# Reordering the second attention's small steps on three engines of a Trainium2 decoder kernel

### What does this kernel compute?

```python
x = _layernorm(x + attn(x))                 # 16 heads, causal mask with ALiBi
x = _layernorm(x + xattn(x, ctx, mask))     # the second attention, 16 heads of width 8
x = _layernorm(x + ffn(x))                  # one of 8 experts a token
...
# second attention
scores = jnp.einsum('bhqd,bhkd->bhqk', Q, K) * NORM
attn = jax.nn.softmax(scores + attn_mask, axis=-1)
attn = attn * attn_mask1
val = jnp.einsum('bhqk,bhkd->bhqd', attn, V).reshape(b, Q.shape[2], -1)
return val @ wo_w.T + wo_b
...
# gate of the third part
logits = x_red @ wg_n.T
gates = jax.nn.softmax(logits, axis=1)
idx = jnp.argmax(gates, axis=1)
```

### Which lines change?

On PE the value products of item `c` now follow its transposes of probabilities directly. Behind them stand the transpose of item `r`, the transpose of item `d`, the logits of `r` and the output product of `d`, in that order. On ACT the copies of the transposed probabilities come ahead of the normalisation of `r`; the copies of both small transposes (`x2T`, `valT`) come behind the exponentials of item `b`. On DVE the sums of item `b` come directly behind the values of `c`, then the gate of `r`, and the residual sum and moments of `d` come last in the step. No instruction is added, removed or changed in size.

```diff
--- before.py
+++ after.py
@@ -764,11 +764,6 @@
                     need(pe, "pos_done", q6 - 1)
                     counts(q6)
                     pe.matmul(ps[:, 7, P:P + E], tri[:, :], oh[:, q6, :], start=False, stop=True).then_inc(sem("rank_done"), 1)
-                if live(d):
-
-                    need_slot(pe, "vtm_in", d, par)
-                    need(pe, "y2_done", d - 1)
-                    pe.transpose(ps[:, 0, 0:P], vtm[:, par, :], ident[:, :]).then_inc(sem("valT_tr"), 1)
                 if live(c):
 
                     if c == 0:
@@ -784,15 +779,6 @@
                             mm.then_inc(sem("PTB_done"), 1)
                 if between:
                     between()
-                if live(r):
-
-                    need(pe, "x2_done", r)
-                    need(pe, "x2T_ev", r - 1)
-                    pe.transpose(ps[:, 1, 0:P], x2[:, r, 0:C], ident[:, :]).then_inc(sem("x2T_tr"), 1)
-                if live(d):
-
-                    need(pe, "valT_ev", d)
-                    pe.matmul(ps[:, 0, P:2 * P], valT[:, :], xwT[:, 3, :], start=True, stop=True).then_inc(sem("wo_done"), 1)
                 if live(c):
 
                     need_slot(pe, "vbd_in", c, par, 32)
@@ -806,12 +792,26 @@
                     mm.then_inc(sem("val_done"), 1)
                 if live(r):
 
+                    need(pe, "x2_done", r)
+                    need(pe, "x2T_ev", r - 1)
+                    pe.transpose(ps[:, 1, 0:P], x2[:, r, 0:C], ident[:, :]).then_inc(sem("x2T_tr"), 1)
+                if live(d):
+
+                    need_slot(pe, "vtm_in", d, par)
+                    need(pe, "y2_done", d - 1)
+                    pe.transpose(ps[:, 0, 0:P], vtm[:, par, :], ident[:, :]).then_inc(sem("valT_tr"), 1)
+                if live(r):
+
                     need(pe, "x2T_ev", r)
                     need(pe, "oh_done", r - 1)
                     need(pe, "pos_done", r - 1)
                     if r == 0:
                         pe.wait_ge(sem("wR_done"), 1)
                     pe.matmul(ps[:, 7, 0:E], x2T[:, :], wR[:, :], start=True, stop=True).then_inc(sem("logit_done"), 1)
+                if live(d):
+
+                    need(pe, "valT_ev", d)
+                    pe.matmul(ps[:, 0, P:2 * P], valT[:, :], xwT[:, 3, :], start=True, stop=True).then_inc(sem("wo_done"), 1)
 
             phase_a(ITEMS + 1, 1, between=lambda: phase_bc(1, 1))
             phase_bc(2, 0, between=lambda: phase_a(ITEMS + 2, 0))
@@ -998,13 +998,6 @@
                     need(act, "SB_done", s - 2, 2, 2)
                     act.activation(qr[:, par, :, :].rearrange("k h (r c) -> k h r c", c=CH),
                                    qk[:, par, 1, :, :].rearrange("k c (h r) -> k h r c", r=TOK), ACT.Copy).then_inc(sem("qr_done"), 1)
-                if live(d):
-                    need(act, "valT_tr", d)
-                    act.activation(valT[:, :], ps[:, 0, 0:P], ACT.Copy).then_inc(sem("valT_ev"), 1)
-                if live(r):
-                    need(act, "y2c_done", r)
-                    need(act, "ln2_rstd", r)
-                    act.activation(x2[:, r, 0:C], y2c[:, :], ACT.Identity, scale=rs[:, 1:2]).then_inc(sem("x2_done"), 1)
                 if live(c):
                     need(act, "val_done", c - 1)
                     for n in range(2):
@@ -1013,9 +1006,9 @@
                 if between:
                     between()
                 if live(r):
-                    need(act, "x2T_tr", r)
-                    need(act, "logit_done", r - 1)
-                    act.activation(x2T[:, :], ps[:, 1, 0:P], ACT.Copy).then_inc(sem("x2T_ev"), 1)
+                    need(act, "y2c_done", r)
+                    need(act, "ln2_rstd", r)
+                    act.activation(x2[:, r, 0:C], y2c[:, :], ACT.Identity, scale=rs[:, 1:2]).then_inc(sem("x2_done"), 1)
                 if live(b):
                     need(act, "sumB_done", b - 1)
                     for n in range(2):
@@ -1023,6 +1016,13 @@
                         need(act, "pB_done", b, n + 1, 2)
                         need(act, "nB_done", b - 1, n + 1, 2)
                         act.activation(eB[:, heads, :], pB[:, heads, :], ACT.Exp).then_inc(sem("eB_done"), 1)
+                if live(r):
+                    need(act, "x2T_tr", r)
+                    need(act, "logit_done", r - 1)
+                    act.activation(x2T[:, :], ps[:, 1, 0:P], ACT.Copy).then_inc(sem("x2T_ev"), 1)
+                if live(d):
+                    need(act, "valT_tr", d)
+                    act.activation(valT[:, :], ps[:, 0, 0:P], ACT.Copy).then_inc(sem("valT_ev"), 1)
                 if live(r):
                     need(act, "gate", r, 2, 4)
                     need(act, "score_done", r - 1)
@@ -1319,14 +1319,10 @@
                     dve.tensor_reduce(out=posf[:, :], in_=orank[:, :], axis=AX.X, op=ALU.add).then_inc(sem("place"), 1)
                     need(dve, "place", q, 2, 2)
                     dve.tensor_copy(pos[:, q:q + 1], posf[:, :]).then_inc(sem("pos_done"), 1)
-                if live(d):
-                    need(dve, "x1o_done", d)
-                    need(dve, "y2c_done", d - 1)
-                    need(dve, "wo_done", d)
-                    dve.tensor_tensor(y2[:, :], ps[:, 0, P:2 * P], x1[:, at(d), :].rearrange("p o c -> p (o c)"), ALU.add).then_inc(sem("y2_done"), 1)
-                    moments(1, "ln2", d, y2[:, :])
                 if live(c):
                     values(c)
+                if live(b):
+                    sums(b)
                 if live(r):
 
                     need(dve, "logit_done", r)
@@ -1340,8 +1336,12 @@
                     dve.tensor_reduce(out=lpm[:, :], in_=lpri, axis=AX.X, op=ALU.max).then_inc(sem("gate"), 1)
                     need(dve, "gate", r, 4, 4)
                     dve.tensor_scalar(oh[:, r, :], lpri, lpm[:, 0:1], None, ALU.is_equal).then_inc(sem("oh_done"), 1)
-                if live(b):
-                    sums(b)
+                if live(d):
+                    need(dve, "x1o_done", d)
+                    need(dve, "y2c_done", d - 1)
+                    need(dve, "wo_done", d)
+                    dve.tensor_tensor(y2[:, :], ps[:, 0, P:2 * P], x1[:, at(d), :].rearrange("p o c -> p (o c)"), ALU.add).then_inc(sem("y2_done"), 1)
+                    moments(1, "ln2", d, y2[:, :])
                 if s == 4:
                     dve.wait_ge(sem("wgr_done"), 1)
                     dve.tensor_tensor(wR[:, :], ps[:, 7, 0:E], wg_r[:, :], ALU.mult).then_inc(sem("wR_done"), 1)
```

### What did one profiled run look like?

The page is one execution under the profiler, slowest core; times in us unless marked ns, Lnnn a source line. Parts: engine busy times, 40 slices in busy tenths (PEclk is TensorE's granted clock), DMA queues, the critical chain, the costliest instruction groups (busy, mean ns, idle before and its releaser), DMA issues.

```text
span 261.5 us, 4844 instructions
## 1 busy us (share of the span) xinstructions
PE 219.6 (84%) x1683; PEld 156.7 (60%) x1683; DVE 167.1 (64%) x455; ACT 112.4 (43%) x255; POOL 103.5 (40%) x110
## 2 busy tenths in 40 slices
PE   7879997999999998989784979968976449999940
PEld 3765565574848393746473878948765324886630
DVE  0666749384848497676687875987967351165760
ACT  1210432345363635434878557666243240455410
POOL 7001120203030303030347279577994433037775
PEclk9999999999999999999996895979869655589995
DMA  5852802311412332299097489987302104330000
GB/s 165 285 221 53 313 14 76 90 50 62 175 63 88 118 127 80 73 229 111 28 104 100 84 90 196 95 78 60 43 20 35 36 13 99 105 85 25 32 12 2
DMA packets 73912, 24.42 MB, mean 93 GB/s; under 512 B 61929, under 2 KB 70568, under 8 KB 73762
## 3 DMA queue, kind: packets, MB, share of 16 engines
q1 hardware_dynamic: 71554, 21.40, 40.9%
q0 software_dynamic: 864, 1.33, 1.7%
q10 hardware_dynamic: 1472, 1.41, 1.6%
HBM read 13.78 MB, written 10.53 MB: 93 GB/s over the span
## 4 chain that ended last, share of the span: by engine, by line
PE 50%; DVE 12%; DMA 11%; issue 8%; POOL 7%; SPq 7%; ACT 4%; POOLq 1%; ACTq 0%; DVEq 0%
PE ps L805 5%; PE ps L650 4%; PE ps L620 4%; PE ps L609 4%; PE ps L664 4%; SPq L422 3%; DMA qk_scr<-qk 3%; DMA wo<-in_wo 3%; SPq L405 3%; DMA vtm<-o_scr 3%; PE ps L893 3%; PE ps L640 2%; POOL nA L493 2%; DMA o_scr<-vn 2%; PE ps L834 2%
## 5 line engine op out<-in xcount | busy, mean ns | idle before, releaser
L493 POOL TENSOR_TENSOR nA<-eA,iA 128x1024 f32<-128x1024 f32 x8 | 15.5, 1933 | 83.2 <-DVE iA L1189 83.2
L620 PE MATMUL ps<-mT,xTa 128*64 128x512 f32 x128 | 29.2, 597 | 3.7 <-DVE zs L1231 3.7
L965 ACT ACTIVATE Zs<-ps 128x512 f32<-128x512 f32 x32 | 18.8, 597 | 28.3 <-PE ps L620 28.3
L609 PE MATMUL ps<-xTa,gT 128*128 128x128 f32 x224 | 26.4, 276 | 0.0
L609 PEld LDWEIGHTS ps<-xTa,gT 128*128 128x128 f32 x224 | 25.6, 192 | 1.0 <-issue 1.0
L511 POOL TENSOR_TENSOR pA<-sB,mB 128x512 f32<-128x512 f32 x16 | 16.7, 1048 | 15.9 <-DVE mB L1288 15.9
L805 PE MATMUL ps<-vbd,pT 128*128 128x128 f32 x128 | 20.4, 327 | 0.5 <-ACT pT L1012 0.4
L521 POOL TENSOR_TENSOR nB<-eA,mk 128x512 f32<-128x512 f32 x16 | 20.4, 1292 | 1.0 <-ACT eA L1025 0.9
L1247 DVE TENSOR_REDUCE mA<-ps 128x16 f32<-128x1024 f32 x8 | 9.8, 1225 | 17.1 <-PE ps L650 15.2
L805 PEld LDWEIGHTS ps<-vbd,pT 128*128 128x128 f32 x128 | 19.5, 241 | 1.2 <-issue 1.2
L620 PEld LDWEIGHTS ps<-mT,xTa 128*64 128x64 f32 x128 | 9.3, 136 | 18.0 <-issue 13.5
(11 more groups left out here) (200 smaller groups left out, 457.6 us busy)
## 6 DMA issues: line engine op xcount, KB each, us to landing
bkt<-xt SPq DMA_DIRECT2D x8, 520.0 KB, 3.6
qk_scr<-qk SPq DMA_DIRECT2D x8, 384.0 KB, 2.5
qk<-qk_scr SPq DMA_DIRECT2D x16, 192.0 KB, 5.1
w<-in_w SPq DMA_DIRECT2D x1, 2048.0 KB
xt<-in_c_fill SPq DMA_DIRECT2D x1, 975.0 KB, 5.8
wq<-in_wq SPq DMA_DIRECT2D x2, 258.0 KB, 3.7
wk<-in_wk ACTq DMA_DIRECT2D x2, 256.0 KB, 3.5
xTa<-in_xT SPq DMA_DIRECT2D x2, 256.0 KB, 3.9
```

What stands on the lines that cost most here:

```text
L493: pool.tensor_tensor(nA[:, par, :].rearrange("p (h k) -> p h k", k=SEQ), eA[:, :, :], over(iA[:, :], SEQ), ALU.mult).then_inc(sem("nA_done ...
L609: mm = pe.matmul(ps[:, q, (h % 4) * P:(h % 4 + 1) * P], gT[:, h, :], xTa[:, i, :], start=True, stop=True)
L620: mm = pe.matmul(ps[w * SEQ:(w + 1) * SEQ, k, :], xTa[:, j, b * SEQ:(b + 1) * SEQ], mT[:, w, n * 4:(n + 1) * 4, :], start=True, stop=True)
L965: act.activation(Zs[:, b, g:g + 4, :].rearrange("p g e -> p (g e)"), bank((q + 2) % 4), ACT.Copy).then_inc(sem("Z_ev"), 1)
```

### What were the times without the change?

| what | value |
|---|---|
| time, median of 3 runs | 263.65 us (262.15 to 265.86) |
| the profiled execution: its own time | 263.71 us |
| the profiled execution: its span | 261.5 us |
| PE busy | 219.6 us (84% of the span) |
| DVE busy | 167.1 us (64%) |
| ACT busy | 112.4 us (43%) |
| POOL busy | 103.5 us (40%) |
| chain that ended last, by engine | PE 50%, DVE 12%, DMA 11%, issue 8%, POOL 7% |

### Faster or slower?

Change in run time: +2.9%.

The change made the kernel slower: 270.68 us (median of 10 runs, 268.8 to 274.5) against 265.31 us (median of 10 runs, 261.48 to 269.81), a ratio of 1.0292 with a 95% interval of 1.0235 to 1.0349. That lies outside the predicted range of 257.5 to 267.0 us. Executions of one kernel differ by up to 4%, the slower ones mostly at a lower granted clock of TensorE, and since the ratios leave slow executions out while the medians may hold some, a ratio is not the quotient of two medians.

A forecast was written before the change was run, and what follows sets the result against it. PE and VectorE were taken to alternate as the limit. The terms -4.2 - 1.4 + 2.8 + 1.0 summed to -1.8 us, from 263.65 to about 262.0 us, range 257.5 to 267.0 us.

The forecast's parts named there:

- The wait for the reloaded attention output goes away: On PE ahead of the value products: the 4.2 us idle for attention output from memory, in early steps, counted fully gained.
- The wait for the normalised rows ahead of the value products goes away too: On PE: of 2.9 us idle, about half, 1.4 us, gained, since steps with VectorE full gain nothing from PE.
- VectorE loses about 0.7 us a step, as the sums must wait for the exponentials: On VectorE: 3.75 us of work before exponentials end at 4.45 us; step about 7.8 us, four steps lose 2.8 us.
- The last item's residual sum waits about 1.0 us for the gate: On VectorE in the last steps: the gate, 0.98 us, now precedes the last item's residual sum, costing about 1.0 us.
- The strongest way to the other side: Reload wait only moved, copies behind exponentials delay scores 0.5 us in four steps: 269.5 us; slower by over 2%: chance 0.11.

### Why was the prediction wrong?

The main cause of the measured outcome is the new order on VectorE. With that order alone, TensorE and ScalarE as they were, the kernel took 276.8 us against 265.5 us, a ratio of 1.044 (1.038 to 1.051); the whole change has 1.029 (1.024 to 1.035). So the reordering of TensorE and ScalarE, set on top of VectorE's, gives about 1.5 points (per cent of the time before) back, some 4 us, and VectorE's order takes 4.4 points, some 12 us.

- **The wait for the reloaded attention output goes away (4.2 us counted as gained).** Right as a mechanism: the store and the reload fell out of the chain that ended last, which had been DMA's for 11% and is now for 1%, and the wait is no longer in TensorE's list. Of the 4.2 us, 0.8 lay behind the last values and not in early steps.
- **The wait for the normalised rows ahead of the value products goes away too (1.4 us counted).** Right in the steps with value products, where 1.4 of the 2.9 us lay; in the last steps a wait of 6.3 us for the same rows took the place of the rest. Together the two gains were put at 5.6 us; the 4 us by which the change as a whole beats VectorE's order alone is the nearest measurement.
- **VectorE loses about 0.7 us a step, as the sums must wait for the exponentials (2.8 us counted).** This is the step that failed. The 0.7 us was the idle time of an engine whose work was merely listed in a new order, with the value products taken to be done in time. In the changed kernel's step the exponential did end as forecast, 4.52 us into it (4.45 forecast), and the sums did not wait for it. But VectorE stood idle 1.93 us in that step for the value products, 17.2 us in all against 7.0 before. Before, residual sum and moments (1.0 us a step) ran ahead of the values, mostly while the value products were at work; the change moved them behind, and with TensorE's new order the output product that they need comes behind the value products as well (182.69 to 183.16 us in that step, the value products to 181.84). And the step became a loop: values, sums, gate, then counts and transposes, value products, values. In three steps of the changed kernel, and in three with VectorE's order alone, the chain that ended last runs through the sums and the gate to the next value products. The step took 9.25 us where 7.8 were forecast. The forecast also started from a short step, 7.12 us; four steps before took 7.85 us on average and four after 9.32, which is 5.9 us in all for the 2.8 counted.
- **The last item's residual sum waits about 1.0 us for the gate.** Wrong in kind and size. From the last values to the last rank (the product that counts the earlier tokens of each expert for the last item) it is 3.2 us more (17.50 against 14.30). With the new order in the last four steps alone it was 0.4 us more, at a ratio of 1.005 (0.998 to 1.013); there the residual sum still came 3.3 us ahead of the last values. With the new order everywhere but in these four steps it was 0.9 us more. The 3.2 us come where both meet: the last steps have the new order, and they start with the residual sum 1.92 us behind the last values, not 1.94 us ahead. VectorE's order alone, in all steps, costs 2.9 of them.
- **The strongest way to the other side was given as 269.5 us,** by copies behind the exponentials that hold the scores back, and a reload wait that is only moved. The time of 270.7 us came close to it by luck, as it did not come by that path: the reload wait did go, and VectorE's order alone is enough for the loss.

How the 4.4 points divide is only partly known. The sums ahead of the gate cost 0.7 points when moved alone (0.0 to 1.4); the rest belongs to the residual sum and moments at the end of the step, or to both together, and those were not moved alone. That the loop through the sums costs the changed kernel its time is read from the chain and not shown by a run: with the gate put back ahead of the sums there, the median of four runs stayed at 271.9 us, as the logits then waited for a copy behind the exponentials on ScalarE.

How much of the loss comes by way of TensorE's clock is open, too. In the profiled executions the granted clock from 164 to 206 us was 0.62 after the change and 0.70 with VectorE's order alone, against 0.86 before, and the value products took 7.2 us more of TensorE's time after than before. At like mean clocks the kernel before took 266.45 to 269.98 us (seven executions at 0.856 to 0.862) and the changed one 270.0 to 271.05 us (four at 0.854 to 0.863). By an estimate from these, some 2 of the 5.4 us between the medians stand at an equal clock, and the rest goes with a lower one. With added products on TensorE that nothing reads, which raised the clock to 0.88, the ratio was still 1.015 (1.000 to 1.030), and with the old order in the last four steps besides, at a clock of 0.92, it was 1.016 (1.007 to 1.024); but these products take time of their own, about 8.6 us of TensorE's, so these runs do not rule out a large share of the clock.

Putting the old order back in the last four steps left 1.017 (1.005 to 1.030), and with the gate ahead of the sums as well 1.012 (1.002 to 1.022), so what remains in the steps with value products is not fully divided between the copies behind the exponentials and the rest. The new order of TensorE and ScalarE with the old one on VectorE was not run, so it is not known what that would cost by itself. That the experts' stage took 2.7 us less in the profile after goes with its granted clock, 0.81 there and 0.75 before; it is no gain of the change that a run shows.

### What carries over to other kernels?

When parts of an in-order engine's step are reordered, do not add up the engine's own work only: write down the loop that each part closes through the other engines, and ask what had been running in the waits that stay. A part that filled a wait, like the residual sum of an older item here, can cost its full length where it is moved behind that wait, and what hangs on it loses its lead.
And measure each engine's order by itself: here the orders of two engines gave part of the time back that the third one's took, and only the third one's alone showed it.

### What did the runs show of the hardware that was not expected?

TensorE's granted clock moves between 0.50 and 1.00 within these steps, and the same 16 value products take 3.76 us at 0.50 (from 187.32 us on in the changed kernel's profile) and 2.02 us at 1.00 (from 151.16 us on). In the same profile the clock was 1.00 from 183.0 to 185.5 us and 0.50 from 186.0 to 192.5 us; before the fall TensorE had run the scores, 32 small bf16 products, from 183.09 to 185.02 us, and then counts and transposes from 185.14 on. From 186 to 199 us it was busy for 12.08 of 13.00 us, at a clock of 0.50 throughout. Of the two levels, 1.2 and 2.4 GHz, tells the Trainium skill, page "TensorE: Matmul & The Clock Gate", section "What's actually happening"; the trace agrees, as the rows show 0.50 and 1.00 and the 3.76 us are 1.86 times the 2.02.
With 42 added products that nothing reads, the clock of 42 us was 0.88 in one profile, where it was 0.62 in the other without them. How much of that is the added work and how much the spread between executions (mean clocks of 0.836 to 0.875 for the changed kernel) a single profile doesn't tell.
